# Linear attention computed as projected head values and turned back, with ScalarE writing the rounded queries and keys

### What is the reference?

```python
def _L1_attn_ref(x, qkv_w, qkv_b, lunchbox, proj_w, proj_b):   # x: layer-normed tokens, 1024 x 128
    h = x @ qkv_w + qkv_b                                      # 8 query heads, 8 value heads of 128
    h = jnp.transpose(h, (0, 2, 1)).reshape(Bsz, 2, Hh, D, Nseq)
    q, v = (h[:, 0], h[:, 1])
    attn = jnp.einsum('bhdn,dr->bhrd', q, lunchbox) * scale    # only sums over tokens and over r are needed
    res = jnp.einsum('bhrd,bhdn->bhnd', attn, v)
    return res.reshape(Bsz, Nseq, Hh * D) @ proj_w + proj_b
# around it:  t = t + _L1_attn_ref(_ln_t(t), ...);  t = t + _L1_ffn_ref(_ln_t(t), ...)
```

### Which lines change?

The value weights are turned and split once, at the start. For each image TensorE multiplies them with the layer-normed tokens (channels by tokens, in an order with stride 8), and `g_head` is applied where ScalarE and VectorE read the result from PSUM. The projection is applied to these head values, two heads at a time, giving the output with channels on the partitions; the bias is added there, and TensorE turns it back to tokens in the banks `bank_a`. The slots of the previous image are made after head 3 instead of head 1, and the gates of the previous image before the second half of the output. The row maxima of the next image begin at head 2. ScalarE writes `qk_hi` from PSUM ahead of `qk_sum`; VectorE wrote it before. Some waits lose a semaphore increment of their own.

```diff
-            def head_weight(i, hd):
-                pe.wait_ge(norm_step, i * NORM_STEPS + G_STEP[hd // 4])
...
-                    for n, (g, w) in enumerate(((g_wv_hi, wp_hi), (g_wv_hi, wp_lo), (g_wv_lo, wp_hi))):
-                        last = mm(bank_s[hd % 2][:, h * HALF:(h + 1) * HALF], g[:, hd, :],
-                                  w[:, 4 * h:4 * h + 4, :].rearrange("p k c -> p (k c)"), start=(n == 0), stop=(n == 2))
+            def head_values(i, hd):
+                s = S[hd % 2]
+                pe.wait_ge(s.drained, s.before(i, "vh", hd // 2))
+                if hd == 0:
+                    pe.wait_ge(lnT_high, 2 * i + 2)
+                for n, (w, t) in enumerate(((wv_hi, lnT_hi), (wv_lo, lnT_hi), (wv_hi, lnT_lo))):
+                    if hd == 0 and n == 2:
+                        pe.wait_ge(lnT_low, 2 * i + 2)
+                    for h in range(2):
+                        last = mm(bank_s[hd % 2][:, h * HALF:(h + 1) * HALF], w[:, hd * C:(hd + 1) * C], t[:, h * HALF:(h + 1) * HALF],
+                                  start=(n == 0), stop=(n == 2))
+            def project_heads(i, pair, ks):
...
+                dst = bank_c[h][:, r * 2 * P:(r + 1) * 2 * P]
+                for k in ks:
+                    for n, (w, v) in enumerate(((wp_hi, vh_hi), (wp_lo, vh_hi), (wp_hi, vh_lo))):
+                        last = mm(dst, w[:, k, :], v[:, 2 * r:2 * r + 2, k * P:(k + 1) * P],
+                                  start=(k == 0 and n == 0), stop=(k == HEADS - 1 and n == 2))
+            def turn_out(i, h):
+                pe.wait_ge(Cb[h].drained, Cb[h].after(i, "attn"))
...
+                    last = nc.tensor.transpose(bank_a[h][:, j * C:(j + 1) * C], outT[:, n * P:(n + 1) * P], ident)
 # TensorE, image():
+                    if not first and n == 0:
+                        turn_out(i - 1, 1)
...
-                head_sums(i)
                 if not last:
                     project_v(i + 1)
-                for hd in range(HEADS):
-                    head_weight(i, hd)
+                head_values(i, 0)
+                head_sums(i)
+                head_values(i, 1)
+                for hd in range(2, HEADS):
                     if not last:
                         for n in MAX_BESIDE[hd]:
                             scores_by_query(i + 1, n)
+                    head_values(i, hd)
+                    if hd == 2:
+                        biases(i)
                     if hd == 3:
-                        biases(i)
-                    if hd >= 4:
-                        for k in (2 * (hd - 4), 2 * (hd - 4) + 1):
-                            linear_attention(i, 0, k)
+                        project_heads(i, 0, range(HEADS))
+                    if hd == 5:
+                        project_heads(i, 1, range(HEADS))
                 if not last:
                     max_rows(i + 1)
+                turn_out(i, 0)
                 for k in range(HEADS):
-                    linear_attention(i, 1, k)
+                    project_heads(i, 2 + k // 4, range(k % 4 * 2, k % 4 * 2 + 2))
                     if not last:
                         scores_by_key(i + 1, k)
 # ScalarE:
                     act.wait_ge(stack_step, i * STACK_STEPS + 1)
+                    nc.scalar.activation(qk_hi[:, h * HALF:(h + 1) * HALF], bank_a[h][:, :], ACT.Identity, bias=vec_s[:, 0:1])
                     nc.scalar.activation(qk_sum[:, h * HALF:(h + 1) * HALF], bank_a[h][:, :], ACT.Identity,
                                          bias=vec_s[:, 0:1]).then_inc(A[h].drained, 1)
...
+                    nc.scalar.copy(by_stride(lnT_hi, h), bank_c[h][:, :].rearrange("c (p k) -> c p k", k=HEADS)).then_inc(lnT_high, 1)
+                for h in range(2):
+                    act.wait_ge(lnT_low, 2 * i + h + 1)
                     nc.scalar.activation(lnT[:, h * HALF:(h + 1) * HALF], bank_c[h][:, :], ACT.Identity,
                                          accum_out=ln1_sum[:, h:h + 1]).then_inc(Cb[h].drained, 1)
...
+                    nc.scalar.activation(vh_hi[:, hd % RING, :], bank_s[hd % 2][:, :], ACT.Copy, scale=g_head[:, hd:hd + 1]).then_inc(vh_high, 1)
 # VectorE:
-                step(V.tensor_copy(qk_hi[:], qk_sum[:]), stack_step, s0, 1)
...
-                for half in range(2):
-                    hs = slice(4 * half, 4 * half + 4)
-                    step(V.tensor_tensor(g_wv[:, hs], wvD_s[:, hs], g_head[:, hs].unsqueeze(2).broadcast_to([P, 4, C]), ALU.mult),
-                         norm_step, s0, 11 + 3 * half)
-                    step(V.tensor_copy(g_wv_hi[:, hs], g_wv[:, hs]), norm_step, s0, 12 + 3 * half)
-                    V.tensor_tensor(g_wv_lo[:, hs], g_wv[:, hs], g_wv_hi[:, hs].bitcast(F32), ALU.subtract).then_inc(norm_step, 1)
+            def low_head_values(i, hd):
+                s = S[hd % 2]
+                dve.wait_ge(vh_high, i * HEADS + (hd + 1))
+                V.scalar_tensor_tensor(out=vh_lo[:, hd % RING, :], in0=bank_s[hd % 2][:, :], scalar=g_head[:, hd:hd + 1],
+                                       in1=vh_hi[:, hd % RING, :].bitcast(F32), op0=ALU.mult, op1=ALU.subtract).then_inc(s.drained, 1)
 # VectorE, image():
+                    if n == 0 and not first:
+                        linear_attended(i - 1, 1)
...
+                low_lnT(i)
                 if not last:
                     make_stacks(i + 1)
-                if not first:
-                    keep_ranks(i - 1)
                 head_weights(i)
...
+                low_head_values(i, 0)
+                low_head_values(i, 1)
+                for hd in range(2, HEADS):
                     if not last:
                         for n in MAX_BESIDE[hd]:
                             row_max(i + 1, n)
...
+                    low_head_values(i, hd)
+                    if hd == 3 and not first:
                         set_slots(i - 1)
...
+                keep_outT(i, 0)
+                linear_attended(i, 0)
+                norm2(i, 0)
                 if not first and not last:
                     set_gates(i - 1)
+                keep_outT(i, 1)
```

More of the change, by code:

```diff
@@ L72, in conv_attn_moe_kernel @@
     VCOLS = C + 1
+    RING = 4
+    PAIRS = HEADS // 2
     ids_dram = nc.dram_tensor("ids_dram", [SLOTS, 1], I32, kind="Internal").ap()
@@ L104, in conv_attn_moe_kernel @@
         routerT_s = sb("routerT_s", [P, EXPERTS])
-        weights = sb("weights", [P, 2 * HEADS * HEADS * C])
-        weff_hi, weff_lo = (weights[:, k * HEADS * HEADS * C:(k + 1) * HEADS * HEADS * C].bitcast(F32R)
-                            .rearrange("p (k h c) -> p k h c", h=HEADS, c=C) for k in range(2))
+        weights = sb("weights", [P, 2 * EXPERTS * HID2])
+        vh_hi, vh_lo = (weights[:, k * RING * N:(k + 1) * RING * N].bitcast(F32R)
+                        .rearrange("p (h n) -> p h n", n=N) for k in range(2))
         W13 = EXPERTS * HID2
@@ L135, in conv_attn_moe_kernel, with by_stride @@
         lnT_lo = sb("lnT_lo", [P, N], F32R)
+        outT = lnT
+        def by_stride(half, h):
+            return half[:].rearrange("c (k p) -> c p k", k=HEADS)[:, h * (P // 2):(h + 1) * (P // 2), :]
         ln1_sum = sb("ln1_sum", [P, 2])
@@ L220, in conv_attn_moe_kernel @@
         K = TILES // 2
[L221 to L224, removed]
+        A = [Uses(sem("a_filled0"), sem("a_drained0"), 7 + TILES, qk=0, xt=1, v=2, scores=3, rows=3 + TILES, turned=4 + TILES, ln2=5 + TILES, route=6 + TILES),
+             Uses(sem("a_filled1"), sem("a_drained1"), 6 + TILES, qk=0, xt=1, v=2, scores=3, rows=3 + TILES, turned=4 + TILES, ln2=5 + TILES)]
+        S = [Uses(sem("s_filled0"), sem("s_drained0"), K + 1 + HEADS // 2, scores=0, rank=K, vh=K + 1),
+             Uses(sem("s_filled1"), sem("s_drained1"), K + HEADS // 2, scores=0, vh=K)]
         Cb = [Uses(sem("c_filled0"), sem("c_drained0"), K + 3, pv=0, ln1=K, qsum=K + 1, attn=K + 2),
-              Uses(sem("c_filled1"), sem("c_drained1"), K + 2, pv=0, ln1=K, attn=K + 1)]
+              Uses(sem("c_filled1"), sem("c_drained1"), K + 3, pv=0, ln1=K, bias=K + 1, attn=K + 2)]
         def routed(bank, i, use):
             past = isinstance(i, int) and i == IMAGES - 1
-            first = bank.first["ln2" if "ln2" in bank.first else "rank"]
+            first = bank.first["turned" if "turned" in bank.first else "rank"]
             return i + 1, use, -first if past else 0
@@ L427, in turn_ln1, with turn_wv @@
                 turn_half(bank_c[h], ln1, h).then_inc(Cb[h].filled, 1)
+            def turn_wv():
+                pe.wait_ge(loaded["attn"], 16 * 7)
+                for h in range(2):
+                    for j in range(4):
+                        last = nc.tensor.transpose(bank_c[h][:, j * C:(j + 1) * C], wvD_s[:, 4 * h + j, :], ident)
+                    last.then_inc(wv_turned, 1)
+                nc.tensor.transpose(bank_s[0][:, 0:P], bpB_s[:], ident).then_inc(wv_turned, 1)
             def head_sums(i):
@@ L446, in head_weight @@
                 last.then_inc(s.filled, 1)
```

(93 more changed lines are left out.)

89 lines of the change are left out of this document (30 added, 59 removed).

### Where does the old version spend its time?

The page is one execution under the profiler, slowest core; times in us unless marked ns, Lnnn a source line. Parts: engine busy times, 40 slices in busy tenths (PEclk is TensorE's granted clock), DMA queues, the critical chain, the costliest instruction groups (busy, mean ns, idle before and its releaser), DMA issues.

```text
span 606.0 us, 8930 instructions
## 1 busy us (share of the span) xinstructions
PE 465.4 (77%) x2785; PEld 393.5 (65%) x2785; DVE 344.7 (57%) x1013; ACT 179.4 (30%) x376; POOL 218.4 (36%) x219
## 2 busy tenths in 40 slices
PE   5889899978977889967794120588888888878847
PEld 3358678865767757766583110488777778777747
DVE  4915975489615796355542288555545545545526
ACT  2051325132250322601230120133333333333333
POOL 0001000102701117111073161457777777777610
PEclk9559899999997999979697555599999999999969
DMA  7000000200002000013102210011111111111177
GB/s 217 4 1 0 1 0 1 71 2 0 2 0 70 2 0 2 1 36 133 53 1 11 83 35 2 27 36 54 53 54 54 53 49 52 50 51 53 44 196 235
DMA packets 23396, 27.06 MB, mean 45 GB/s; under 512 B 5574, under 2 KB 18630, under 8 KB 23208
## 3 DMA queue, kind: packets, MB, share of 16 engines
q1 hardware_dynamic: 17176, 16.98, 9.6%
q0 software_dynamic: 6176, 9.51, 5.4%
HBM read 17.54 MB, written 9.07 MB: 44 GB/s over the span
## 4 chain that ended last, share of the span: by engine, by line
PE 29%; DVE 18%; POOL 18%; issue 16%; DMA 14%; ACT 3%; POOLq 0%; SPq 0%; DVEq 0%; ACTq 0%
PE bank_c L350 13%; DMA ids_dram<-tok_sb,slots_sb 8%; POOL ids_dram L1210 7%; PE bank_s L350 7%; PE bank_a L350 6%; POOL probs_sb L1242 5%; DMA probs_sb<-ln_dram,tok_slot_sb 4%; POOL y_dram L1246 4%; DVE ln_sb L838 3%; DVE row_max_sb L805 2%; DVE weights_sb L866 2%; DVE tie_sb L920 1%; PE bank_c L584 1%; DVE v_ext_sb L798 1%; POOL rstd_sb L1205 1%
## 5 line engine op out<-in xcount | busy, mean ns | idle before, releaser
L1153 DVE TENSOR_TENSOR probs_sb<-probs_sb,bank_s 128x341 f32<-128x341 f32 x72 | 36.8, 511 | 83.5 <-ACT probs_sb L739 83.5
L1246 POOL DMA_INDIRECT y_dram<-probs_sb,id_slot_sb x72 | 71.5, 993 | 31.9 <-issue 20.6
L1242 POOL DMA_INDIRECT probs_sb<-ln_dram,tok_slot_sb x72 | 69.3, 962 | 32.5 <-issue 18.3
L350 PE MATMUL bank_s<-weights_sb,x_hi_sb 128*128 x288 | 76.1, 347 | 4.0 <-DVE x_lo_sb L1148 2.1
L350 PE MATMUL bank_c<-v_ext_sb,probs_sb 128*128 128x129 f32 x512 | 66.6, 293 | 16.1 <-DVE t_sb L880 11.0
L350 PEld LDWEIGHTS bank_c<-v_ext_sb,probs_sb 128*128 128x128 f32 x512 | 64.2, 207 | 18.9 <-DVE t_sb L880 11.4
L1205 POOL TENSOR_TENSOR rstd_sb<-var_eps_sb,minus_half_sb 128x4 f32<-128x4 f32 x16 | 16.3, 1016 | 165.4 <-DVE var_eps_sb L832 165.1
L1210 POOL DMA_INDIRECT ids_dram<-tok_sb,slots_sb x48 | 47.4, 987 | 70.4 <-DVE slots_sb L965 37.3
L693 ACT CAST weights_sb<-bank_s 128x1024 fp32r<-128x1024 f32 x32 | 32.4, 1013 | 88.3 <-PE bank_s L350 88.3
L838 DVE TENSOR_SCALAR ln_sb<-t_sb,mean_var_sb,rstd_sb 128x128 f32<-128x128 f32 x64 | 23.5, 431 | 52.8 <-POOL rstd_sb L1205 52.6
L805 DVE TENSOR_REDUCE row_max_sb<-bank_a 128x1 f32<-128x512 f32 x64 | 41.8, 687 | 17.4 <-PE bank_a L350 16.1
(11 more groups left out here) (181 smaller groups left out, 908.3 us busy)
## 6 DMA issues: line engine op xcount, KB each, us to landing
probs_sb<-y_dram SPq DMA_DIRECT2D x16, 256.0 KB, 5.3
probs_sb<-in_w_dram SPq DMA_DIRECT2D x1, 2728.0 KB, 9.5
xc_sb<-in_x_dram SPq DMA_DIRECT2D x4, 512.0 KB, 4.5
ln_dram<-ln_sb SPq DMA_DIRECT2D x4, 512.0 KB, 3.4
probs_sb<-ln_dram,tok_slot_sb POOLq DMA_INDIRECT x72, 2.5
y_dram<-probs_sb,id_slot_sb POOLq DMA_INDIRECT x72, 2.3
out_dram<-ln_sb SPq DMA_DIRECT2D x4, 256.0 KB, 3.4
ids_dram<-tok_sb,slots_sb POOLq DMA_INDIRECT x48
```

Of the source, the lines that this page charges most:

```text
L350: return nc.tensor.matmul(bank, lhsT, rhs, start=start, stop=stop)
L1153: V.tensor_tensor(hidden[k % 2][:, 0:HID], silu1[k % 2], bank_s[k % 2][:, H13 + HID:H13 + HID2], ALU.mult).then_inc(hidden_ready, 1)
L1242: G.indirect_dma_start(x_rows[k], None, ln2_dram, bass.IndirectOffsetOnAxis(ap=tok_slot[:, k:k + 1], axis=0)).then_inc(gathered[k], 16)
L1246: G.indirect_dma_start(y_dram, bass.IndirectOffsetOnAxis(ap=id_slot[:, k:k + 1], axis=0), y_rows[k], None).then_inc(scattered[k], 16)
```

### How long did it take before?

| | us |
|---|---|
| median of 3 runs | 611.25 (608.9 to 612.08) |
| profiled execution, its own time | 607.84 |
| span of the profile | 606.0 |
| PE busy | 465.4 (77%) |
| weight loads busy | 393.5 (65%) |
| DVE busy | 344.7 (57%) |
| ACT busy | 179.4 (30%) |
| POOL busy | 218.4 (36%) |

### Did it help?

Run time went up by 2.0%.

The changed kernel takes 621.69 us (median of 10 runs, 616.95 to 625.73) against 609.84 us before (median of 10, 604.48 to 614.54). The ratio is 1.020, with a 95% interval of 1.016 to 1.025: about 12 us slower. The profiled execution took 619.67 us, with a span of 617.8 us.

The account below looks back on a forecast made before the run. Three images of four were taken as bound by the loop of slots, GpSimd scatters, their landing and the reciprocal root. Terms 1.7 + 1.9 + 3.2 + 1.5 = 8 us, partly absorbed by overlap, gave 616 us, range 605 to 624.

Parts of the forecast that it names:

- sum of 8 us: Whole kernel: the terms 1.7, 1.9, 3.2 and 1.5 us added to 8 us, of which overlap should absorb some.
- The loop sets the pace: Three images of four: slots, 16 GpSimd scatters, a 15.99 us wait and the reciprocal root bound the time, not engine throughput.
- The first image was forecast as even: First image: VectorE's saving of 3.6 us is eaten where a projection waits for the low part just made.
- VectorE's saving of 3.6 us: First image: VectorE saves 3.6 us, eaten by a projection's wait for the low part just made.
- 0.6 us earlier in the middle images: Ahead of the slots: work removed against work added there makes middle images about 0.6 us earlier.
- ScalarE's two more passes, 1.3 us an image: Between projection and transposes of x: rounded queries written first add two passes of about 0.65 us, +1.3 us.
- Gates and turned output behind the roots, +1.2 us: Behind the GpSimd wait: gates (about 1.6 us) precede the second output half, its transposes follow it, +1.2 us.
- 1.9 were forecast: A middle image as a whole: about +1.9 us.
- The 1.7 us for the first round: First term of the sum, 1.7 us; the prediction gives no working for it.
- The last image, +3.2 and +1.5 us: Last image: 3.2 us in the sum, with slower matmuls and nothing to hide behind; turned output adds 1.5 us to the tail.
- Waiting for four heads: Last image: without stacks and row maxima to hide behind and with slower matmuls, this wait costs about 2 us more.
- The strongest other side, about 604 us by earlier slots: Every image: shorter scaled-weight chain advances slots 2 to 3 us, all else hides behind scatters; about 604 us; no own chance.

### Why was the prediction right, and where it was not?

The forecast was 616 us, slower, with a range of 605 to 624, and the kernel took 621.69 us against 609.84. Direction, range and the bounding loop were right. That the sum of 8 us came near the 12 is in part luck: a first image put at even lost 7.1 us, and terms that were too large made up for some of it.

**The main cause** is the order in which the work of VectorE and TensorE is woven, and not the new arithmetic. Images 1 to 3 are paced by a loop: VectorE's slots, GpSimd's 16 index scatters, their landing, and the reciprocal roots behind them. The change puts the slots behind four low parts and two pairs of row maxima, and bunches the next image's row maxima at the end. With nothing but the slots moved to head 1, ahead of all row maxima, the ratio to the kernel before fell from 1.020 (1.016 to 1.025) to 0.991 (0.987 to 0.994), about 18 us, more than the whole loss. From VectorE's keeping of the next image's values, its move out of PSUM, to the slots it was then 4.3 us instead of 10.1 (7.8 before the change). With the old places of both, slots and row maxima, the ratio was 1.004 (1.001 to 1.006): about 10 of the 12 us came back. In the traces the loss is 7.1 us in the first image, in which no slots are made, 3.0 from there to the first scatter, and 1.3 and 1.9 us in the next two rounds; scatters with their landing and the tail gave back 1.4.

**The loop sets the pace.** Said in the prediction, and borne out. Scatters and landings took 107.7 us in the sum after and 108.6 before, and a run that moved row maxima ahead of the slots (16.0 us instead of 10.1 from the values to the slots) had a ratio of 1.028 (1.023 to 1.033).

**The first image was forecast as even, and this is the step that failed.** The prediction let VectorE's saving of 3.6 us be eaten where a projection waits for a low part just made, and charged nothing else. The saving was eaten, but earlier: the head sums came 3.4 us later (67.51 for 64.14), so the next values were kept at 68.27 us for 68.48. The stretch behind them, to the next image's first attended tile, grew from 41.5 to 48.8 us (50.1 in a second run), and the prediction had nothing for it. It had named the wrong wait, too. The first projection takes heads 0 and 1, whose low parts were long made, and it started without a gap. What waited were the score pairs behind bunched row maxima, and the turned maxima behind the last low part (3.09 us). Of the 7.3 us, 5.0 are more idle time on TensorE (7.6 us for 2.6) and 2.3 more busy time, at a granted clock of 0.83 instead of 1.00; 49 us at 0.83 are worth 40.7 us of full clock, no more than the 42 us before. So the new arithmetic is not dearer; it is fed in a relay. Feeding TensorE in the old order, with room for eight heads, brought the stretch to 45.0 us and the idle time to 2.9 us, though the clock stayed at 0.81. Row maxima beside every head, without that order, left it at 47.0 and 48.5 us in two runs that are alike up to there. Full clock at its start with the new order, in the run that wrote the split without its stride, left it at 47.3 us. No run took away both the relay and the half clock at the start, so that the two together make up all of the 7.3 us is not shown.

**"0.6 us earlier in the middle images", from the norm's transposes to the slots.** It was 0.95 us later in image 1 (15.95 us for 15.0) and 1.1 us later in image 2. The prediction's terms give 0.6 only with the 1.4 us of value matmuls taken as hidden: 1.13 for the split of the turned tokens into a high and a low part, 0.65 for ScalarE's pass and 2.3 for two more low parts of head values, less 3.6 for the scaled weights and 1.13 for the split's old place. Two of them were mis-sized. Split and pass made the head sums 2.2 to 2.4 us later, for 1.8: the stride of 8 makes each half of the split 1.06 us on ScalarE and 1.05 on VectorE, 0.59 and 0.69 us without it, and ScalarE was done 2.9 us after the last transpose, for 0.7 us before. And from the keeping of the values to the slots it took 2.3 us more (10.1 for 7.8), where 1.2 were counted: the low parts of heads 2 and 3, each behind its row maxima, also waited for ScalarE (0.52 and 0.19 us in image 1), and the output's bias stood between them (0.22).

**ScalarE's two more passes, 1.3 us an image.** About right. From ScalarE's first pass to the last transpose of x it took 3.0 us in image 2 for 1.9 before. Taking the two passes out gave 1.011 (1.004 to 1.017) for 1.020, but those intervals overlap.

**Gates and turned output behind the roots, +1.2 us.** Wrong in sign. The first tile of the next image was attended 4.5 us behind the root's start (191.27 to 195.79) instead of 6.2 (182.60 to 188.80), as the second output half's norm work moved behind that tile. More matmuls were then left on TensorE (48 for 32), and the next transposes began 10.7 us behind the root's start for 11.1, so 0.4 us sooner. That the middle round came out at +1.3 us where 1.9 were forecast is luck: this error and that of the slots have opposite signs. The 1.7 us for the first round, a term whose working the prediction does not give, measured 3.0.

**The last image, +3.2 and +1.5 us.** The first was too much: the round that ends in image 3 lost 1.9 us. Waiting for four heads was to cost 2 us net; from the head sums to the slots it took 10.1 us for 10.9, the scaled weights being gone. The second was about right where it acts and did not show in the total. From the last landing to the first expert gather it took 43.8 us for 42.1, of which the turned output is 1.13 us. Behind it, GpSimd's expert loop, which the change leaves alone, took 191.2 us from first gather to last scatter, for 193.3 in the one trace of the kernel before; why is open. So the whole tail was 262.9 us for 263.5.

**The strongest other side, about 604 us by earlier slots.** It did not come as the slots were placed. With them after head 1 the ratio of 0.991 is 604 us on the scale of the first chip, but that this is the same number is chance: there the slots pass the row maxima as well, and the first image's loss, which that rival did not have, is still in it.

### What carries over to other kernels?

When a loop through another engine paces the kernel, look at each operation ahead of the one that starts the loop and count it in full, with its waits for other engines. Rewoven work wants its own estimate of the order in which TensorE is fed: a relay of one matmul group and one eviction at a time cost twice here, 5.0 us of gaps and a clock of 0.83 for 1.00. An operation that seems to be in the way may be the filler of a gap: moving the head sums ahead of two groups of matmuls cost 3%. And a term that comes out near its forecast may hide two errors of opposite sign: check its parts.

### What did the runs show of the hardware?

A gap on TensorE was paid again behind it: after a wait of 3.22 us the 16 matmuls of two columns took 3.55 us for 1.84, and the next 16, of 128 columns, took 3.47 for 1.79. The clock also fell without a gap: in the changed kernel's first image TensorE ran from 61.7 to 68 us with none over 0.1 us, the 16 matmuls of two columns from 65.6 to 67.5 us among them, and the granted clock was 1.00 up to 68 us and 0.50 from 68.5 us. In windows that hold no change it was 0.50 or 1.00. The Trainium skill, TensorE: Matmul & The Clock Gate, Part 1, gives these two states of the gate as 1.2 and 2.4 GHz, and says that the throttled one is the default. On the two states the trace agrees: half-microsecond windows of that stretch show 0.50 from 74.0 us and 1.00 from 75.0 us, with 0.57 only in the one between. What the default is no run here shows.

Writing 512 fp32r columns with a stride of 8 elements took 1.06 us on ScalarE and 1.05 us on VectorE, against 0.59 and 0.69 us without the stride. On TensorE, loading 128 tokens taken with that stride as weights took 326 ns on average in the first image's stretch of the kernel before, at a granted clock of 1.00; loading the two parts of the scaled weights, without a stride, took 188 to 198 ns there.

The sum of scatters and landings in one execution ranged from 108 to 119 us over the runs, a spread as large as most of the effects looked for; only ratios against the kernel before on the same chip told them apart.
